# Quantised feed-forward of a decoder: a tile's maximum and inverse ahead of the row of the tile two before it, on VectorE

## The chip, the cores and the metric

One core of one Trainium2 chip runs the whole program, a decoder of two layers over 16 states. The metric is the device time of one execution in microseconds. The kernel before takes 1961.56 us, median of 3 runs (1961.15 to 1961.64). Time is spent on TensorE (PE; its weight loads are PEld), VectorE (DVE), ScalarE (ACT), GpSimd (POOL) and SyncE (SP), which each work through a queue of their own in order and meet at semaphores.

## What is computed

The decoder takes `x` of 16 states, each 256 positions x 256 features, through a latent attention, a cross attention, a quantised feed-forward, a state-space layer, a full cross attention and a second feed-forward, each followed by a residual and a layer norm. The change is in the third of these:

```python
def _weight_quant(w):
    scale = 1.0 / jnp.clip(jnp.mean(jnp.abs(w)), 1e-05)
    wq = jnp.clip(jnp.round(w * scale), -1.0, 1.0) / scale
...
def _act_quant(x):
    scale = 127.0 / jnp.clip(jnp.max(jnp.abs(x), axis=-1, keepdims=True), 1e-05)
    xq = jnp.clip(jnp.round(x * scale), -128.0, 127.0) / scale
...
def _bitlinear(x, w):
    return jnp.einsum('bsi,oi->bso', _act_quant(x), _weight_quant(w))
gate = jax.nn.silu(_bitlinear(x, w_gate))
up = _bitlinear(x, w_up)
return _bitlinear(gate * up, w_down)
...
x = _layernorm(x + _L0_ffn_ref(x, L0_ffn_w_gate, L0_ffn_w_up, L0_ffn_w_down), axis=-1)
```

The inner width is 1024. Each position (a row of 1024 hidden values) is quantised with its own largest magnitude, so the hidden values of a tile must all be there before the first can be rounded.

## The kernel before

`quantized_feed_forward` works through 32 tiles of 128 positions, numbered n; a state i has two, n = 2i (the even tile, t = 0) and n = 2i + 1 (the odd tile, t = 1). The weights lie quantised in SBUF as whole numbers. Buffers that a tile uses exist twice, by t (`gate`, `hidden`, `h_qT`, `h_max`, `h_inv`, `out_scale`) or by the parity of the state. In PSUM there is one place each for the gate product, the up product, the turned hidden values, the turned state and the output row `Y_BANK`. A tile goes through these steps:

- **POOL** `round_state` (L1186) rounds a state with the inverse of its own maximum; **PE** `turn_state` (L1084) turns it with 4 transposes; **ACT** `integers_of_state` (L1145) takes it out of PSUM.
- **PE** `gate_products` and `up_products` (both L1092, 4 matmuls each); **ACT** `gate_tile` (L1151) does the SiLU.
- **DVE** `hidden_product` (L1241) multiplies gate and up into `hidden`, 1024 wide.
- **DVE** `measure_hidden` takes the row maximum (L1246), makes the scale from it (L1248) and the inverse `h_inv` (L1250), with a drain of the engine's pipeline ahead of each.
- **POOL** `round_hidden` rounds the tile (L1206) with that inverse, then waits until the row of tile n - 2 is added and writes the output scale (L1209).
- **PE** `turn_hidden` (L1104) turns the rounded tile with 8 transposes; **ACT** `integers_of_hidden` (L1155) takes it out; **PE** `down_products` (L1110) makes the output row in `Y_BANK`, after the row before it has been taken out.
- **DVE** `add_row` (L1255) scales that row and adds the residual; behind an odd tile `moments` makes the statistics of the state's two rows (L1262, L1265).
- **POOL** `row_statistics` (L1197 to L1202) makes the reciprocal deviation and the offset of the norm; **ACT** `normalize` (L1161) writes the state.

The order on each engine is written out by hand. PE, for each tile n: turn tile n, up product of n + 2, gate product of n + 3, down product of n, and behind an even tile the turn of a state two ahead. POOL, for each state i:

```python
round_state(i + 2, e, i + 2)
round_hidden(TT * i + 1, 1)
scale_inputs(i + 2, e)
round_hidden(TT * i + 2, 0)
row_statistics(i, e)
```

DVE, for each tile: its product, then (from n = 2 on) `finish_row` of tile n - 2, which is `add_row` and behind an odd tile `moments`, then the measurement of tile n. The last two rows follow behind the loop. DMAs are few here: SyncE loads the next stage's weights and copies the weights of a later stage in the first half of the stage.

Of the kernel before, what the change touches and what calls it, by code (L numbers as in the profile page):

```python
# [13 lines left out]
P = 128  # L14
# [24 lines left out]
ALU = mybir.AluOpType  # L39
# [119 lines left out]
def tile_of(core, i, t):  # L159

    return core.X[:, i, t * D:(t + 1) * D]
# [874 lines left out]
def quantized_feed_forward(nc, core):  # L1036
# [4 lines left out]
    w_scale = core.quant_scale  # L1041
    TILES = B * TT
    with ExitStack() as mem:
        def sb(name, shape, dt=F32):
            return mem.enter_context(nc.sbuf_tensor(f"quant_{name}", shape, dt))

        def sem(name):
            return core.semaphore(f"quant_{name}")
# [3 lines left out]
        in_scale = sb("in_scale", [P, 2, 2, TT])  # L1052
        gate, hidden = sb("gate", [P, 2, INNER]), sb("hidden", [P, 2, INNER])
        h_qT = sb("h_qT", [P, 2, IT, P], BF16)
        h_max, h_scale, h_inv, out_scale = (sb(n, [P, 2]) for n in ("h_max", "h_scale", "h_inv", "out_scale"))

        out_scaled = sem("out_scaled")
        x_measured, x_rounded, x_turned, xT_ready, in_scaled = (sem(n) for n in ("x_measured", "x_rounded", "x_turned", "xT_ready", "in_scaled"))
        gate_raw, up_raw, gated, hidden_ready, h_measured, h_rounded = (sem(n) for n in ("gate_raw", "up_raw", "gated", "hidden_ready", "h_measured", "h_rounded"))
# [4 lines left out]
        def wide(b):  # L1064
            return ps[:, b:b + 2, :].rearrange("p b n -> p (b n)")
# [4 lines left out]
        with nc.Block() as block:  # L1070
            @block.sync
            def _(sp):
                for dst, src in core.ssm_loads:
                    sp.dma_start(dst, src).then_inc(core.ssm_in, 16)
                for dst, src in core.to_stage:
                    sp.dma_start(dst, src).then_inc(core.weights_staged, 16)
# [102 lines left out]
            @block.gpsimd  # L1179
            def _(pool):  # L1180
                def round_state(i, e, free):
                    pool.wait_ge(x_measured, 1 if i < B - 1 else 2)
                    if free is not None:
                        pool.wait_ge(x_turned, free)
                    for t in range(TT):
                        last = nc.gpsimd.tensor_scalar(x_round[:, t, :], tile_of(core, i, t), core.x_inv[:, i, t:t + 1], ROUND, ALU.mult, ALU.add)  # L1186
                    last.then_inc(x_rounded, 1)

                def scale_inputs(i, e):
                    for n in range(2):  # L1190
                        last = nc.gpsimd.tensor_scalar(in_scale[:, e, n], core.x_scale[:, i], w_scale[:, n:n + 1], None, ALU.mult)
                    last.then_inc(in_scaled, 1)

                def row_statistics(i, e):
                    tiles = slice(TT * e, TT * (e + 1))
                    pool.wait_ge(mean_ready, i + 1)
                    nc.gpsimd.tensor_tensor(core.shifted[:, tiles], core.moments[:, tiles, 1], core.eps[:, tiles], ALU.add)  # L1197
                    nc.gpsimd.tensor_tensor(core.minus_mean[:, tiles], core.zeros[:, tiles], core.moments[:, tiles, 0], ALU.subtract)
                    pool.drain()
                    nc.gpsimd.tensor_tensor(core.rstd[:, tiles], core.shifted[:, tiles], core.minus_half[:, tiles], ALU.pow)  # L1200
                    pool.drain()
                    nc.gpsimd.tensor_tensor(core.offset[:, tiles], core.minus_mean[:, tiles], core.rstd[:, tiles], ALU.mult).then_inc(rstd_ready, 1)  # L1202

                def round_hidden(n, t):
                    pool.wait_ge(h_measured, n + 1)
                    nc.gpsimd.tensor_scalar(hidden[:, t, :], hidden[:, t, :], h_inv[:, t:t + 1], ROUND, ALU.mult, ALU.add).then_inc(h_rounded, 1)  # L1206
                    if n >= 2:
                        pool.wait_ge(row_added, n)
                    nc.gpsimd.tensor_scalar(out_scale[:, t:t + 1], h_scale[:, t:t + 1], w_scale[:, 2:3], None, ALU.mult).then_inc(out_scaled, 1)  # L1209

                def pair_steps(j, last_pair):
                    for e in range(2):
                        i = 2 * j + e
                        if not last_pair:
                            round_state(i + 2, e, i + 2)
                        round_hidden(TT * i + 1, 1)
                        if not last_pair:
                            scale_inputs(i + 2, e)
                        if not (last_pair and e == 1):
                            round_hidden(TT * i + 2, 0)  # L1220
                        row_statistics(i, e)

                round_state(0, 0, None)
                scale_inputs(0, 0)
                round_state(1, 1, 1)
                scale_inputs(1, 1)
                round_hidden(0, 0)
                for j in range(STEPS):
                    pair_steps(j, j == STEPS - 1)

            @block.vector
            def _(dve):
                def scale_states(which):
                    nc.vector.tensor_scalar(core.x_scale[:, which], core.x_max[:, which], 1e-5, 1.0 / 127.0, ALU.max, ALU.mult)
                    dve.drain()
                    nc.vector.reciprocal(core.x_inv[:, which], core.x_scale[:, which]).then_inc(x_measured, 1)

                def hidden_product(n, e, t):
                    dve.wait_ge(gated, n + 1)
                    dve.wait_ge(up_raw, n + 1)  # L1240
                    nc.vector.scalar_tensor_tensor(hidden[:, t, :], wide(UP_BANK), in_scale[:, e, 1, t:t + 1], gate[:, t, :], ALU.mult, ALU.mult).then_inc(hidden_ready, 1)  # L1241

                def measure_hidden(t):
                    one = slice(t, t + 1)
                    dve.drain()
                    nc.vector.tensor_reduce(h_max[:, one], hidden[:, t, :], AX.X, ALU.max, apply_absolute_value=True)  # L1246
                    dve.drain()
                    nc.vector.tensor_scalar(h_scale[:, one], h_max[:, one], 1e-5, 1.0 / 127.0, ALU.max, ALU.mult)  # L1248
                    dve.drain()
                    nc.vector.reciprocal(h_inv[:, one], h_scale[:, one]).then_inc(h_measured, 1)  # L1250

                def add_row(n, i, e, t):
                    dve.wait_ge(down_raw, n + 1)
                    dve.wait_ge(out_scaled, n + 1)
                    nc.vector.scalar_tensor_tensor(core.rows[:, TT * e + t, :], ps[:, Y_BANK, 0:D], out_scale[:, t:t + 1],  # L1255
                                                   tile_of(core, i, t), ALU.mult, ALU.add).then_inc(row_added, 1)

                def moments(i, e):
                    tiles = range(TT * e, TT * (e + 1))
                    dve.drain()  # L1260
                    for n in tiles:
                        nc.vector.bn_stats(core.stats[:, n, :], core.rows[:, n, :])  # L1262
                    dve.drain()
                    for n in tiles:
                        last = nc.vector.bn_aggr(core.moments[:, n, :], core.stats[:, n, :])  # L1265
                    last.then_inc(mean_ready, 1)

                def finish_row(n):
                    i, t = divmod(n, TT)
                    add_row(n, i, i % 2, t)  # L1270
                    if t == TT - 1:
                        moments(i, i % 2)

                nc.vector.memset(first_row[:], 0.0).then_inc(row_added, 1)
                scale_states(slice(0, B - 1))
                nc.vector.tensor_reduce(core.x_max[:, B - 1], core.X[:, B - 1, :].rearrange("p (t d) -> p t d", d=D), AX.X, ALU.max, apply_absolute_value=True)
                dve.drain()
                scale_states(slice(B - 1, B))
                dve.wait_ge(in_scaled, 1)
                for n in range(TILES):  # L1280
                    i, t = divmod(n, TT)
                    if t == 0:
                        dve.wait_ge(in_scaled, i + 1)
                    hidden_product(n, i % 2, t)
                    if n >= 2:
                        finish_row(n - 2)
                    measure_hidden(t)
                for n in (TILES - 2, TILES - 1):
                    finish_row(n)

# [1208 lines left out]
```

## Time and profile before

| what | value |
|---|---|
| median of 3 runs | 1961.56 us (1961.15 to 1961.64) |
| the profiled execution's own time | 1956.64 us |
| its span, first to last instruction | 1954.9 us |
| mean granted TensorE clock over the span | 0.953 of full speed |
| busy over the span: PE, DVE, ACT, POOL | 90%, 59%, 47%, 24% |
| the quantised feed-forward in the span | about 836 to 997 us |
| its tiles on DVE: product, maximum, scale, inverse | 1.28, 1.22, 0.15, 0.16 us |
| its tiles elsewhere: rounding on POOL, SiLU and integers on ACT | 1.12, 1.11, 1.02 us |

An engine's time in one stretch, and what ended its idle time, are read from the trace of one execution. A time in square brackets behind an instruction is how long its engine was idle ahead of it, and the arrow names what it waited for. The clock is a share of full speed: 1.00 is 2.4 GHz and 0.50 is 1.2 GHz. Matmul ends are modelled and overlap the next matmul, so steps on PE are best taken from start to start.

### The profile page before, as it was taken

To read this page: it belongs to the slowest core of one execution; us is meant where nothing else is said; L and a number is where in the kernel's file an instruction comes from. 1 tells how busy PE (TensorE), PEld (TensorE's weight loads), DVE (VectorE), ACT (ScalarE), POOL (GpSimd) and SP (SyncE) were. 2 spreads that over 40 slices of the span, in tenths; PEclk is the share of its full clock that TensorE was granted. 3 is DMA by queue.
4 is the path that set the end of the run, shared out by engine and by line. 5 is a ranking of instruction groups with operands and counts; after the bars stand their busy time and mean duration, and the time that the engine had idled before them with its cause. 6 is when DMAs were issued, how large, how long until landed. Compare 5 with 4: busy or idle time off the path is not lost. (4 is left out here: it accounts for less than half of the span.)

```text
span 1954.9 us, 33206 instructions
## 1 busy us (share of the span) xinstructions
PE 1757.7 (90%) x12378; PEld 1458.8 (75%) x12378; DVE 1159.0 (59%) x2316; ACT 925.6 (47%) x1742; POOL 471.9 (24%) x777
## 2 busy tenths in 40 slices
PE   2799999966999999878859969979999999999997
PEld 2677777745777787645549969958888888888886
DVE  4567777744677777568847869844345253452532
ACT  2377777642655565556637646633133131331311
POOL 3533443001121312045527745400000000000000
PEclk7699999978999999989959989989999999999999
DMA  4966665518877777070000024240001010010000
GB/s 152 205 134 134 142 152 135 104 27 216 180 157 181 169 154 156 7 245 23 1 1 2 2 95 141 82 149 12 12 22 33 1 33 11 22 33 1 22 19 15
DMA packets 107315, 165.09 MB, mean 84 GB/s; under 512 B 13808, under 2 KB 85872, under 8 KB 102768
## 3 DMA queue, kind: packets, MB, share of 16 engines
q1 hardware_dynamic: 102032, 158.73, 32.4%
q10 hardware_dynamic: 5120, 4.20, 1.1%
q8 instruction: 101, 1.65, 0.4%
q14 instruction: 62, 0.51, 0.1%
HBM read 116.23 MB, written 54.00 MB: 87 GB/s over the span
## 5 line engine op out<-in xcount | busy, mean ns | idle before, releaser
L2213 ACT ACTIVATE ffn_hidden_slots<-ps,ffn_sh 128x512 f32<-128x512 f32 x128 | 88.0, 688 | 424.2 <-PE ps L2099 424.2
L2099 PE MATMUL ps<-ffn_uT_hi,h 128*128 128x512 f32 x512 | 200.4, 391 | 2.3 <-DVE ffn_uT_lo L2256 2.3
L2099 PE MATMUL ps<-ffn_gT_hi,ffn_h 128*128 128x512 f32 x512 | 200.0, 391 | 2.0 <-DVE ffn_gT_lo L2269 2.0
L2099 PE MATMUL ps<-ffn_gT_lo,ffn_h 128*128 128x512 f32 x512 | 200.1, 391 | 0.0
L2099 PE MATMUL ps<-ffn_uT_lo,h 128*128 128x512 f32 x512 | 199.9, 390 | 0.0
L649 ACT ACTIVATE cross_probs<-ps 128x512 f32<-128x512 f32 x192 | 114.9, 600 | 99.9 <-PE ps L459 61.5
L148 POOL TENSOR_TENSOR shifted<-moments,eps 128x4 f32<-128x4 f32 x8 | 1.6, 200 | 659.4 <-DVE moments L2289 659.4
L649 ACT ACTIVATE latent_probs<-ps 128x512 f32<-128x512 f32 x192 | 115.4, 602 | 85.9 <-PE ps L459 41.7
L888 DVE TENSOR_REDUCE latent_neg_max<-ps 128x2 f32<-128x512 f32 (+1 forms) x192 | 129.7, 682 | 43.9 <-PE ps L438 30.8
L2267 DVE CAST ffn_hT_hi<-ffn_hidden_slots 128x512 fp32r<-128x512 f32 x64 | 27.4, 427 | 195.3 <-ACT ffn_hidden_slots L2213 195.3
L888 DVE TENSOR_REDUCE cross_neg_max<-ps 128x2 f32<-128x512 f32 (+1 forms) x192 | 129.2, 682 | 12.7 <-PE ps L438 12.4
L438 PE MATMUL ps<-keys,queries 96*128 96x512 f32 x256 | 124.9, 489 | 0.0
L459 PE MATMUL ps<-queries,keys 128*128 128x256 f32 x512 | 123.9, 323 | 0.0
L2099 PEld LDWEIGHTS ps<-ffn_uT_hi,h 128*128 128x128 f32 x512 | 96.2, 188 | 21.8 <-DVE ffn_uT_lo L2256 2.7
L2099 PEld LDWEIGHTS ps<-ffn_gT_hi,ffn_h 128*128 128x128 f32 x512 | 96.3, 188 | 21.2 <-DVE ffn_gT_lo L2269 2.4
L2099 PEld LDWEIGHTS ps<-ffn_uT_lo,h 128*128 128x128 f32 x512 | 96.4, 188 | 19.1
L2099 PEld LDWEIGHTS ps<-ffn_gT_lo,ffn_h 128*128 128x128 f32 x512 | 96.4, 188 | 18.9
L2267 DVE CAST ffn_gT_hi<-ffn_hidden_slots 128x512 fp32r<-128x512 f32 x64 | 27.4, 427 | 136.4 <-ACT ffn_hidden_slots L2213 136.4
L2099 PE MATMUL ps<-ffn_xT_hi,w 128*128 128x512 f32 x256 | 100.8, 394 | 2.4 <-DVE ffn_xT_lo L2244 2.4
L2099 PE MATMUL ps<-ffn_xT_lo,w 128*128 128x512 f32 x256 | 100.6, 393 | 0.0
L454 PE MATMUL ps<-queries,keys 128*128 128x128 f32 x512 | 95.6, 309 | 0.0
L810 POOL TENSOR_TENSOR shifted<-moments,eps 128x2 f32<-128x2 f32 x32 | 16.0, 501 | 303.0 <-DVE moments L947 303.0
(430 smaller groups left out, 5295.3 us busy)
## 6 DMA issues: line engine op xcount, KB each, us to landing
latent_split<-latent_qk_hi SPq DMA_DIRECT2D x16, 512.0 KB, 3.5
latent_split<-latent_qk_lo SPq DMA_DIRECT2D x16, 512.0 KB, 4.5
queries<-latent_split SPq DMA_DIRECT2D x32, 256.0 KB, 5.7
keys<-latent_split SPq DMA_DIRECT2D x32, 256.0 KB, 7.3
cross_split<-cross_qk_hi SPq DMA_DIRECT2D x16, 512.0 KB, 3.6
cross_split<-cross_qk_lo SPq DMA_DIRECT2D x16, 512.0 KB, 4.9
queries<-cross_split SPq DMA_DIRECT2D x32, 256.0 KB, 4.8
keys<-cross_split SPq DMA_DIRECT2D x32, 256.0 KB, 6.2
```

Of the source, the lines that this page charges most:

```text
L148: nc.gpsimd.tensor_tensor(core.shifted[:, 0:tiles], core.moments[:, 0:tiles, 1], core.eps[:, 0:tiles], ALU.add)
L438: last = nc.tensor.matmul(halved(b), q[0:2 * ROWS, p, P:S], k[0:2 * ROWS, p], start=False, stop=True, skip_group_check=True)
L454: last = nc.tensor.matmul(quarters(b)[:, m, :], k[:, p, a, P:S], q[:, p, P:S], start=False, stop=True, skip_group_check=True)
L459: last = nc.tensor.matmul(halved(b)[:, a, :], k[:, p, a, 0:P], q[:, p, :], start=False, stop=True, skip_group_check=True)
L649: nc.scalar.activation(probs[:, q % 2, "ABC".index(step), :], ps[:, SECOND_RING + ring[step, i, g] % 2, :], ACT.Exp, scale=scale).then_inc ...
L810: nc.gpsimd.tensor_tensor(core.shifted[:, tiles], core.moments[:, tiles, 1], core.eps[:, tiles], ALU.add)
L888: nc.vector.tensor_reduce(out, scores, AX.X, ALU.max, negate=True).then_inc(max_taken, 1)
L2099: last = nc.tensor.matmul(out_ap, a, b, start=start and n == 0, stop=stop and n == 1, **kw)
L2213: nc.scalar.activation(hidden_slots[:, n % 2], ps[:, HIDDEN_BANK + o % 4, :], ACT.Gelu, scale=scales[:, o:o + 1]).then_inc(activated, 1)
L2267: nc.vector.tensor_copy(target[0][:, o], hidden_slots[:, n % 2])
```

## The change

In the loop over tiles on DVE, `measure_hidden` moves ahead of `finish_row(n - 2)`. As a tile's scale is now written before the row of tile n - 2 has used the scale in its place, `h_scale` gets four columns instead of two and is indexed by n modulo 4, on DVE and on POOL.

```diff
-        h_max, h_scale, h_inv, out_scale = (sb(n, [P, 2]) for n in ("h_max", "h_scale", "h_inv", "out_scale"))
+        h_max, h_inv, out_scale = (sb(n, [P, 2]) for n in ("h_max", "h_inv", "out_scale"))
+        h_scale = sb("h_scale", [P, 4])
...
-                    nc.gpsimd.tensor_scalar(out_scale[:, t:t + 1], h_scale[:, t:t + 1], w_scale[:, 2:3], None, ALU.mult).then_inc(out_scaled, 1)
+                    nc.gpsimd.tensor_scalar(out_scale[:, t:t + 1], h_scale[:, n % 4:n % 4 + 1], w_scale[:, 2:3], None, ALU.mult).then_inc(out_scaled, 1)
...
-                def measure_hidden(t):
-                    one = slice(t, t + 1)
+                def measure_hidden(n, t):
+                    one, scale = slice(t, t + 1), slice(n % 4, n % 4 + 1)
...
                     hidden_product(n, i % 2, t)
+                    measure_hidden(n, t)
                     if n >= 2:
                         finish_row(n - 2)
-                    measure_hidden(t)
```

On DVE, the piece of the queue for one state in the loop, before: an odd tile's product, the row of the tile two before it, the statistics, and then the odd tile's maximum, scale and inverse; behind them the next even tile.

```order
L1241 SCALAR_TENSOR_TENSOR quant_hidden<-ps,quant_in_scale,quant_gate 128x1024
L1255 SCALAR_TENSOR_TENSOR rows<-ps,quant_out_scale,state 128x256
L1262 BN_STATS stats<-rows 128x6 x2
L1265 BN_AGGR moments<-stats 128x2 x2
L1246 TENSOR_REDUCE quant_h_max<-quant_hidden 128x1
L1248 TENSOR_SCALAR quant_h_scale<-quant_h_max 128x1
L1250 RECIPROCAL quant_h_inv<-quant_h_scale 128x1
L1241 SCALAR_TENSOR_TENSOR quant_hidden<-ps,quant_in_scale,quant_gate 128x1024
L1255 SCALAR_TENSOR_TENSOR rows<-ps,quant_out_scale,state 128x256
L1246 TENSOR_REDUCE quant_h_max<-quant_hidden 128x1
L1248 TENSOR_SCALAR quant_h_scale<-quant_h_max 128x1
L1250 RECIPROCAL quant_h_inv<-quant_h_scale 128x1
```

The same piece in the changed kernel, whose lines stand one further down in the file:

```order
L1242 SCALAR_TENSOR_TENSOR quant_hidden<-ps,quant_in_scale,quant_gate 128x1024
L1247 TENSOR_REDUCE quant_h_max<-quant_hidden 128x1
L1249 TENSOR_SCALAR quant_h_scale<-quant_h_max 128x1
L1251 RECIPROCAL quant_h_inv<-quant_h_scale 128x1
L1256 SCALAR_TENSOR_TENSOR rows<-ps,quant_out_scale,state 128x256
L1263 BN_STATS stats<-rows 128x6 x2
L1266 BN_AGGR moments<-stats 128x2 x2
L1242 SCALAR_TENSOR_TENSOR quant_hidden<-ps,quant_in_scale,quant_gate 128x1024
L1247 TENSOR_REDUCE quant_h_max<-quant_hidden 128x1
L1249 TENSOR_SCALAR quant_h_scale<-quant_h_max 128x1
L1251 RECIPROCAL quant_h_inv<-quant_h_scale 128x1
L1256 SCALAR_TENSOR_TENSOR rows<-ps,quant_out_scale,state 128x256
```

Maximum, scale and inverse have moved directly behind the product in both tiles; the row, and behind the odd tile the statistics, stand behind them.

On POOL the order is the same in both kernels. From the variance steps of one state, which use DVE's `moments`, to the rounding of the next even tile, in the changed kernel:

```order
L1198 TENSOR_TENSOR shifted<-moments,eps 128x2
L1199 TENSOR_TENSOR minus_mean<-zeros,moments 128x2
L1201 TENSOR_TENSOR rstd<-shifted,minus_half 128x2
L1203 TENSOR_TENSOR offset<-minus_mean,rstd 128x2
L1187 TENSOR_SCALAR quant_x_round<-state,x_inv 128x256 x2
L1207 TENSOR_SCALAR quant_hidden<-quant_hidden,quant_h_inv 128x1024
L1210 TENSOR_SCALAR quant_out_scale<-quant_h_scale,quant_scale 128x1
L1192 TENSOR_SCALAR quant_in_scale<-x_scale,quant_scale 128x2 x2
L1207 TENSOR_SCALAR quant_hidden<-quant_hidden,quant_h_inv 128x1024
```

Nothing has moved there: the first `quant_hidden` is the odd tile's rounding, and the steps that need `moments` stand ahead of it.

## Rows read from the trace of the kernel before

**Rows 1.** Stretches, one state: length; PE, PEld, DVE, ACT, POOL busy; granted clock; DMA.

```profile
887.37:896.43 9.06, 7.82 (x52) 5.24 (x52) 7.47 (x15) 5.81 (x7) 5.46 (x13) 1.00 0.00 1
```

**Rows 2.** Waits, 855 to 978 us: engine, line waited for, total us, times, longest.

```profile
POOL shifted L1197 <- DVE moments L1265: 33.6, 14, 2.8
...
POOL quant_hidden L1206 <- DVE quant_h_inv L1250: 14.3, 15, 2.3
```

**Rows 3.** Instructions in order of time on POOL: start, us, what, [idle before].

```profile
887.28 1.12 POOL L1206 TENSOR_SCALAR quant_hidden<-quant_hidden,quant_h_inv 128x1024 f32<-128x1024 f32 x1
...
890.06 1.12 POOL L1206 TENSOR_SCALAR quant_hidden<-quant_hidden,quant_h_inv 128x1024 f32<-128x1024 f32 x1 [0.84 <-DVE quant_h_inv L1250]
...
893.93 0.19 POOL L1197 TENSOR_TENSOR shifted<-moments,eps 128x2 f32<-128x2 f32 x1 [2.48 <-DVE moments L1265]
...
895.45 0.93 POOL L1186 TENSOR_SCALAR quant_x_round<-state,x_inv 128x256 f32<-128x256 f32 x2
896.35 1.12 POOL L1206 TENSOR_SCALAR quant_hidden<-quant_hidden,quant_h_inv 128x1024 f32<-128x1024 f32 x1
...
985.76 1.12 POOL L1206 TENSOR_SCALAR quant_hidden<-quant_hidden,quant_h_inv 128x1024 f32<-128x1024 f32 x1 [0.25 <-DVE quant_h_inv L1250]
```

**Rows 4.** Instructions in order of time on PE, the same state.

```profile
888.46 1.09 PE L1104 MATMUL ps<-ident,quant_hidden 128*128 128x128 f32 x8 [0.44 <-POOL quant_hidden L1206]
889.39 1.03 PE L1092 MATMUL ps<-quant_up_w,quant_x_qT 128*128 128x512 bf16 x4
...
891.12 1.04 PE L1110 MATMUL ps<-quant_down_w,quant_h_qT 128*128 128x256 bf16 x8
891.99 1.04 PE L1104 MATMUL ps<-ident,quant_hidden 128*128 128x128 f32 x8
...
894.59 1.04 PE L1110 MATMUL ps<-quant_down_w,quant_h_qT 128*128 128x256 bf16 x8
896.43 0.66 PE L1084 MATMUL ps<-ident,quant_x_round 128*128 128x128 f32 x4 [0.81 <-POOL quant_x_round L1186]
897.53 1.09 PE L1104 MATMUL ps<-ident,quant_hidden 128*128 128x128 f32 x8 [0.44 <-POOL quant_hidden L1206]
```

**Rows 5.** Instructions in order of time on DVE, the odd tile of that state.

```profile
890.52 1.28 DVE L1241 SCALAR_TENSOR_TENSOR quant_hidden<-ps,quant_in_scale,quant_gate 128x1024 f32<-128x1024 f32 x1 [0.56 <-PE ps L1092]
892.19 0.48 DVE L1255 SCALAR_TENSOR_TENSOR rows<-ps,quant_out_scale,state 128x256 f32<-128x256 f32 x1 [0.38 <-PE ps L1110]
...
893.60 0.25 DVE L1265 BATCH_NORM_AGGREGATE moments<-stats 128x2 f32<-128x6 f32 x2
893.93 1.22 DVE L1246 TENSOR_REDUCE quant_h_max<-quant_hidden 128x1 f32<-128x1024 f32 x1
...
895.46 0.16 DVE L1250 RECIPROCAL quant_h_inv<-quant_h_scale 128x1 f32<-128x1 f32 x1
```

**Rows 6.** Instructions in order of time on DVE, the first two tiles.

```profile
843.92 1.28 DVE L1241 SCALAR_TENSOR_TENSOR quant_hidden<-ps,quant_in_scale,quant_gate 128x1024 f32<-128x1024 f32 x1 [6.49 <-ACT quant_gate L1151]
...
846.82 0.16 DVE L1250 RECIPROCAL quant_h_inv<-quant_h_scale 128x1 f32<-128x1 f32 x1
846.93 1.28 DVE L1241 SCALAR_TENSOR_TENSOR quant_hidden<-ps,quant_in_scale,quant_gate 128x1024 f32<-128x1024 f32 x1
```

**Rows 7.** Instructions in order of time on PE, the end of the stage.

```profile
984.57 1.03 PE L1110 MATMUL ps<-quant_down_w,quant_h_qT 128*128 128x256 bf16 x8 [1.20 <-ACT quant_h_qT L1155]
986.93 1.97 PE L1104 MATMUL ps<-ident,quant_hidden 128*128 128x128 f32 x8 [1.33 <-POOL quant_hidden L1206]
```

**Rows 8.** Stretches with pauses of PE: in the cross attention, and this stage's end.

```profile
454.40:457.80 3.40, 1.89 (x14) 1.51 (x13) 0.69 (x1) 0.58 (x1) 0.00 (x0) 1.00 0.92 135
...
988.00:997.00 9.00, 2.77 (x13) 1.52 (x11) 1.49 (x5) 2.12 (x3) 1.27 (x4) 0.50 0.00 0
```

**Rows 9.** Instructions in order of time on PE: ahead of that stretch, and the stage's start.

```profile
452.93 0.39 PE L58 MATMUL ps<-cross_xT_hi,cross_w_q_hi 128*128 128x256 f32 x1 [1.40 <-DVE cross_xT_lo L900]
...
841.00 1.91 PE L1092 MATMUL ps<-quant_up_w,quant_x_qT 128*128 128x512 bf16 x4
```

More of the change, by code:

```diff
@@ L1247, in measure_hidden @@
                     dve.drain()
-                    nc.vector.tensor_scalar(h_scale[:, one], h_max[:, one], 1e-5, 1.0 / 127.0, ALU.max, ALU.mult)
+                    nc.vector.tensor_scalar(h_scale[:, scale], h_max[:, one], 1e-5, 1.0 / 127.0, ALU.max, ALU.mult)
                     dve.drain()
-                    nc.vector.reciprocal(h_inv[:, one], h_scale[:, one]).then_inc(h_measured, 1)
+                    nc.vector.reciprocal(h_inv[:, one], h_scale[:, scale]).then_inc(h_measured, 1)
                 def add_row(n, i, e, t):
```

## The prediction, made before the changed kernel was run

> **What bounds the kernel now.** The chain of waits on the page was read first. It covers only the last third of the program and says nothing of the stage that is changed, so that stage has to be read from its own stretch. The stretches view then shows what a steady turn looks like: a turn handles one state, that is two tiles, and in 9.06 us no engine is full. TensorE, the busiest, has 7.82 us by its modelled ends, VectorE 7.47, GpSimd 5.46 [rows 1]. So a loop of waits through several engines sets the period, and the waits view names it: GpSimd waits 33.6 us, 14 times, for VectorE's `moments`, more than any other wait in the stage, while its wait for the inverse `h_inv` makes 14.3 us [rows 2].
>
> The instructions in order of time close the loop. GpSimd starts the odd tile's rounding at 887.28 and again at 896.35, a period of 9.07 us [rows 3]. The 1.12 us rounding lets TensorE turn the tile at 888.46, the up product of the next odd tile follows at 889.39 and the down product at 891.12 [rows 4]. VectorE's product of that next odd tile starts at 890.52, held by the up product. The row of the tile two before it starts at 892.19, held for 0.38 us by the down product; the statistics end at 893.60 + 0.25 = 893.85 [rows 5]. GpSimd, which has waited 2.48 us for just that, starts at 893.93, finishes the state's variance steps, rounds a state at 895.45 and only then rounds the odd tile at 896.35 [rows 3]. Nothing in this circle has slack: TensorE stands idle 0.81 us before the state's turn and 0.44 us before the tile's, both times for GpSimd [rows 4].
>
> The point for this change is in the same rows. The odd tile's inverse is ready at 895.46 + 0.16 = 895.62 [rows 5], 0.73 us before GpSimd can use it at 896.35. GpSimd's wait for `moments` comes first in its queue, and the rounding of the odd tile is behind it.
>
> **The change, part by part.** No instruction is added or removed. On VectorE three small steps and their drains move ahead of the row. In the odd tile the row's 0.48 us and the statistics behind it move back; in the even tile only the row.
>
> *Odd tile.* Before, the row starts 892.19 - 890.52 = 1.67 us after the product starts [rows 5]. After, the maximum, scale and inverse stand between. The trace has this sequence already: the first two tiles have no row, and from the first product's start at 843.92 to the next instruction's start at 846.93, which waited for nothing, it is 3.01 us [rows 6]. The down product, which let the row start after 1.67 us, is long done by then and holds nothing. So the row, the statistics and GpSimd's whole queue come 3.01 - 1.67 = **1.34 us later in every turn**, and the period becomes 10.41 us. It counts for states 0 to 14, whose statistics lie behind an odd tile's measurement: 15 x 1.34 = 20.1 us. State 15's rows are finished after the loop, in the old order.
>
> The gain that stands against it: by the first tiles' rows the inverse ends 846.82 + 0.16 - 843.92 = 3.06 us after the product's start [rows 6], so the odd one comes at 893.58, some 2.0 us sooner than 895.62. It waits in GpSimd's queue for the `moments`, which are later, so I cost it at nothing. Only at the end does it show: before the last tile's rounding GpSimd waits 0.25 us for the inverse alone [rows 3], and this goes: -0.25 us.
>
> *Even tile.* The inverse comes sooner by the row's 0.48 us and its drain, about 0.56 us. GpSimd's wait for it, 0.84 us, falls [rows 3], but its rounding ended at 890.06 + 1.12 = 891.18 before too, and TensorE turned that tile at 891.99, behind its down product [rows 3, 4]. The 0.81 us of slack grow; nothing is gained. The even row starts 3.01 us after its product, which now follows the statistics where the odd maximum stood [rows 5]: at 893.93 + 3.01 = 896.94 in the time of the old turn. The odd tile's down product, which must wait for it, is issued 9.07 us after 891.12, at 900.19. That wait stays hidden.
>
> *What is late next.* The even tile's down product needs the odd row, now finished at 892.67 + 1.34 = 894.01. TensorE reaches that product at 894.59 [rows 4], with 0.58 us to spare. GpSimd's output scale now waits for a row that VectorE does right behind the inverse (0.48 us), while GpSimd is busy rounding for 1.12 us; no wait. The wider `h_scale` costs nothing: the instructions are of the same shapes, and no DMA moves.
>
> *TensorE's clock.* The pause before the state's turn grows from 0.81 to 2.15 us, with 0.44 us behind it. The trace doesn't show such a loop, so this is bounded from both sides. At the lower end the granted clock stays at 1.00, as in the steady turns [rows 1], and as in the stretch from 454.40 to 457.80, right behind a pause of 1.40 us at 452.93, with TensorE busy 1.89 us of 3.40 [rows 8, 9]: 0 us. At the other end every turn begins at the lower level: the eight transposes take 1.97 us instead of 1.09 and the four up products 1.91 instead of 1.03 [rows 4, 7, 9], 0.88 + 0.88 = 1.76 us on the loop, 15 x 1.76 = 26 us. The nearest row in kind is the stage's end. After pauses of 1.20 and 1.33 us round one down product the transposes ran slow, and the granted clock of the stretch behind them is 0.50 [rows 7, 8]. There the work between the pauses was thinner than it will be in the loop, where 7 us of dense work follow each pause. I take that some turns lose part of it and most lose nothing: 4 us, which is two to three of the fifteen in full. A clock below 1.00 cannot make the loop shorter, so there is no gain to bound.
>
> **The sum**, against the profiled execution's 1956.64 us (1.7 us more than its span): 20.1 - 0.25 + 4 = +23.9, so 1980.5 us. That execution lies 4.92 us under the median of the three runs, 1961.56, and the change is the same in both: **about 1985 us** as a median.
>
> **The rivals.**
>
> *The clock falls in every turn.* +20 + 26 gives 1961.56 + 46 = about 2007 us. For it: the fall at the stage's end after pauses shorter than 2.15 us. Against it: the held clock at 454 to 457. [...] Chance 0.08.
>
> *The inverse is what the loop waits for, and the kernel gets faster.* If GpSimd reached the odd tile's rounding before its inverse, that is if the statistics were in before the inverse with more than the 1.5 us of variance steps and 0.9 us of state rounding to spare, the 2.0 us would come off each turn, as far as TensorE allows: it is idle 0.81 + 0.44 = 1.25 us in a turn, so 15 x 1.25 = 19 us at most, about 1943 us. Against it stands the order of GpSimd's queue, the same in both kernels, and its 2.48 us wait for `moments` in a turn where it doesn't wait for the odd inverse at all. Chance 0.04.
>
> *The 1.34 us are absorbed.* If the down product held the row much longer than 0.38 us, or GpSimd's `moments` had slack before TensorE needs the tile, the order would not matter and the time would stay at 1961. TensorE's 0.81 and 0.44 us idle directly behind GpSimd speak against any slack. Chance 0.04.
>
> **How the numbers follow.** The forecast has 0.84. Its own parts: with the clock held throughout it gives 1961.56 + 19.9 = 1981.4, and with half of the 26 us lost 1994.5. The four executions shown lie between 1956.64 and 1961.64, so I allow 2.5 us under the first. Range 1979 to 1994; it leaves out the rivals and the tails of the forecast. Slower by over 0.2% (3.9 us, about what a measurement of this kernel can tell from no change) 0.92, same 0.04, faster 0.04.
>
> **What would show each step.** Right: a period of about 10.4 us between roundings of odd tiles; VectorE's row 3.0 us behind the odd product with no idle time before it; GpSimd's wait for `moments` growing by 1.3 us in each turn and its wait for the inverse of even tiles shrinking; TensorE idle over 2 us before the state's turn. The clock's part is right if the granted clock in the stage falls to the lower level in a few turns only. Wrong: a period of 9.1 us or less, GpSimd idle before the odd rounding for `h_inv`, or no row of transposes near 1.97 us inside the loop.

## The result, and the profile after

The changed kernel takes 1982.59 us, median of 4 runs (1982.07 to 1984.46), against 1961.36 us for the kernel before in the runs set against it: a ratio of 1.0117, 95% interval 1.0098 to 1.0135. It is slower, by about 21 us, inside the range and 2.4 us under the forecast. The profiled execution has 1982.07 us, 25.4 more than the one of before.

In order of time on GpSimd, around two turns of the loop (start, us, what, [idle before]), and GpSimd's steps on the `moments` of state 0 (858.10) and of state 13 (1001.38):

```profile
858.10 0.20 POOL L1198 TENSOR_TENSOR shifted<-moments,eps 128x2 f32<-128x2 f32 x1 [4.06 <-DVE moments L1266]
...
890.24 0.20 POOL L1198 TENSOR_TENSOR shifted<-moments,eps 128x2 f32<-128x2 f32 x1 [5.56 <-DVE moments L1266]
...
894.60 1.12 POOL L1207 TENSOR_SCALAR quant_hidden<-quant_hidden,quant_h_inv 128x1024 f32<-128x1024 f32 x1
...
900.67 0.20 POOL L1198 TENSOR_TENSOR shifted<-moments,eps 128x2 f32<-128x2 f32 x1 [4.67 <-DVE moments L1266]
...
902.19 0.94 POOL L1187 TENSOR_SCALAR quant_x_round<-state,x_inv 128x256 f32<-128x256 f32 x2
903.11 1.12 POOL L1207 TENSOR_SCALAR quant_hidden<-quant_hidden,quant_h_inv 128x1024 f32<-128x1024 f32 x1
...
912.92 0.20 POOL L1198 TENSOR_TENSOR shifted<-moments,eps 128x2 f32<-128x2 f32 x1 [6.51 <-DVE moments L1266]
...
1001.38 0.20 POOL L1198 TENSOR_TENSOR shifted<-moments,eps 128x2 f32<-128x2 f32 x1 [6.10 <-DVE moments L1266]
```

These answer to [rows 3]. From 890.24 to 900.67 a turn has 10.43 us, where it had 9.07. The even rounding at 894.60 waits for nothing any more, and the time that it gained has gone into the wait for `moments`: 4.67 us instead of 2.48, which is the 1.34 us of lateness and the 0.84 us by which GpSimd was done sooner. The next turn, to 912.92, has 12.25 us. In order of time on VectorE, the odd tile of the first of the two:

```profile
895.93 1.28 DVE L1242 SCALAR_TENSOR_TENSOR quant_hidden<-ps,quant_in_scale,quant_gate 128x1024 f32<-128x1024 f32 x1 [2.38 <-PE ps L1093]
...
898.83 0.16 DVE L1251 RECIPROCAL quant_h_inv<-quant_h_scale 128x1 f32<-128x1 f32 x1
898.93 0.48 DVE L1256 SCALAR_TENSOR_TENSOR rows<-ps,quant_out_scale,state 128x256 f32<-128x256 f32 x1
```

Against [rows 5], the row starts 3.00 us after its product instead of 1.67, with no idle time ahead of it. The inverse is ready at 898.99, and GpSimd uses it at 903.11: 4.1 us of lead that nothing takes up. In order of time on TensorE, across the boundary of the two turns and at the start of the one behind them:

```profile
900.00 1.04 PE L1111 MATMUL ps<-quant_down_w,quant_h_qT 128*128 128x256 bf16 x8
903.19 0.66 PE L1085 MATMUL ps<-ident,quant_x_round 128*128 128x128 f32 x4 [2.15 <-POOL quant_x_round L1187]
904.29 1.97 PE L1105 MATMUL ps<-ident,quant_hidden 128*128 128x128 f32 x8 [0.44 <-POOL quant_hidden L1207]
...
916.55 1.09 PE L1105 MATMUL ps<-ident,quant_hidden 128*128 128x128 f32 x8 [0.44 <-POOL quant_hidden L1207]
```

The pause of 0.81 us [rows 4] is 2.15 us. Behind it, at 904.29, the eight transposes take 1.97 us, as at the end of the stage before [rows 7]; a turn later they take 1.09 again. Stretches of those two turns, and of 140 us of the loop (length; PE, PEld, DVE, ACT, POOL busy; granted clock; DMA):

```profile
893.87:904.29 10.42, 7.77 (x52) 5.24 (x53) 7.40 (x14) 5.81 (x8) 5.46 (x13) 0.98 0.00 1
904.29:916.55 12.26, 9.09 (x52) 6.22 (x53) 7.39 (x14) 5.85 (x8) 5.46 (x13) 0.87 0.01 2
...
860.00:1000.00 140.00, 107.69 (x652) 71.33 (x666) 93.20 (x177) 74.48 (x90) 69.40 (x152) 0.93 0.17 53
```

The longer turn is the one with the lower granted clock; before, the steady turns had 1.00 [rows 1].

### The profile page after: what moved, and what is told of

Its sections match the earlier page's. It is cut to its first block and busy times, and to the rows that moved or that the text cites. A ratio compares the mean times of both kernels' runs of the same rounds, so it can differ in the third digit from the quotient of the medians.

```text
span 1980.3 us, 33111 instructions
## 1 busy us (share of the span) xinstructions
PE 1760.4 (89%) x12283; PEld 1457.9 (74%) x12378; DVE 1158.5 (59%) x2316; ACT 926.7 (47%) x1742; POOL 472.4 (24%) x777
```

## The experiments

Nine kernels were run, each set against the kernel before on the same chip. Theory L is the prediction's: the odd tile's measurement holds up the statistics, GpSimd waits for these ahead of the odd rounding, and TensorE's longer pause costs clock. All edits are shown against the changed kernel.

**Which tile costs.** Only even tiles, or (with `t == 1`) only odd tiles, are measured ahead of the row:

```diff
-                    measure_hidden(n, t)
+                    if t == 0:
+                        measure_hidden(n, t)
                     if n >= 2:
                         finish_row(n - 2)
+                    if not (t == 0):
+                        measure_hidden(n, t)
```

> Only the even tiles are measured ahead of the row; odd tiles keep the old order. Theory L (the odd tile's measurement delays the state's statistics, GpSimd waits for them ahead of the odd rounding, 1.34 us a turn, and TensorE's longer pauses cost some clock on top): no change from before, 1957 to 1962 us, a period of 9.07 us, GpSimd's wait for the even inverse down from 0.84 us by about 0.56. Rival R (the later even row, which frees the one place for output rows, is what costs): half of the 21 us or more, above 1970 us.

> Only the odd tiles are measured ahead of the row; even tiles keep the old order. Theory L: the whole loss of the change, 1980 to 1986 us, quiet turns of 10.41 us and some turns longer by 0.9 to 1.9 us where the granted clock fell. Rival R (the later even row costs): near the kernel before, below 1970 us.

Even tiles alone: 1956.33 us, ratio 0.9989 (0.9979 to 0.9999). Odd tiles alone: 1982.82 us, ratio 1.0114 (1.0100 to 1.0129), all of the change's loss. Rival R, the later even row as the cost, falls. Even tiles alone come out just under the 1957 to 1962 us expected. In that kernel's trace the stage takes 995.02 - 845.23 = 149.79 us from VectorE's first product to GpSimd's last `moments`, where it took 993.74 - 843.92 = 149.82, so the 2 us between the medians are not earned in the stage. In order of time on GpSimd, even tiles alone:

```profile
895.22 0.19 POOL L1198 TENSOR_TENSOR shifted<-moments,eps 128x2 f32<-128x2 f32 x1 [2.87 <-DVE moments L1266]
...
900.04 1.12 POOL L1207 TENSOR_SCALAR quant_hidden<-quant_hidden,quant_h_inv 128x1024 f32<-128x1024 f32 x1 [0.46 <-DVE quant_h_inv L1251]
...
904.28 0.19 POOL L1198 TENSOR_TENSOR shifted<-moments,eps 128x2 f32<-128x2 f32 x1 [2.85 <-DVE moments L1266]
```

The turn is 9.06 us. GpSimd's wait for the even inverse is 0.46 us instead of 0.84, so it came 0.38 us sooner (expected: 0.56), and GpSimd only waits longer for `moments`.

**What the clock costs.** TensorE's pause is filled with matmuls whose result the next turn overwrites; this adds work that the computation does not use:

```diff
+                def fill_pause():
+                    for c in range(6):
+                        nc.tensor.matmul(ps[:, XT_BANK, :], down_w[:, c, 0:P], gate_w[:, 0, 0:BANK], start=True, stop=True)
...
                             if t == 0 and not last_pair:
+                                fill_pause()
                                 turn_state(2 * j + e + 2)
```

> The changed kernel, with six matmuls of 512 columns into the idle bank of the turned state ahead of each state's turn in the loop (14 times, their result is overwritten by the turn), so that TensorE's pause is about as long as before the change. Theory L with its clock part: the granted clock stays at 1.00 in the loop, every turn takes 10.4 us, and the time is 1978 to 1981 us, 2 to 5 under the change. If the long turns have another cause than the clock: they stay, and the time is 1982 us or more.

1977.11 us, ratio 1.0097 (1.0081 to 1.0113): by medians 5 to 6 us less than the change and the odd-only kernel, by doing more, where 2 to 5 was expected. Two of its six executions, at 1981.9 and 1982.0 us, lie among those of the odd-only kernel, so the time is less certain than the clock in the trace. Its loop in one stretch, and the pause in order of time on TensorE:

```profile
860.00:1000.00 140.00, 119.42 (x754) 77.05 (x766) 99.42 (x188) 77.42 (x95) 74.27 (x163) 1.00 0.16 54
```

```profile
904.25 0.66 PE L1085 MATMUL ps<-ident,quant_x_round 128*128 128x128 f32 x4 [0.84 <-POOL quant_x_round L1192]
905.34 1.09 PE L1109 MATMUL ps<-ident,quant_hidden 128*128 128x128 f32 x8 [0.44 <-POOL quant_hidden L1212]
```

The granted clock is 1.00, and TensorE's pause is 0.84 us, where it was 0.81 before the change. The turns take 10.39 to 10.42 us, but for two of 10.75 us, and the long ones of the changed kernel are gone. What is left of the loss, 1977.11 - 1958.34 = 18.8 us, is the order's own, with what the filling itself costs.

**Where the loop closes.** GpSimd's variance steps go behind the odd tile's rounding; VectorE keeps the changed order, or (second kernel) has the old one back:

```diff
                         round_hidden(TT * i + 1, 1)
+                        if i >= 1:
+                            row_statistics(i - 1, 1 - e)
                         if not last_pair:
                             scale_inputs(i + 2, e)
                         if not (last_pair and e == 1):
                             round_hidden(TT * i + 2, 0)
-                        row_statistics(i, e)
+                        else:
+                            row_statistics(i, e)
```

> The changed kernel, with GpSimd's variance steps of state i - 1 moved from ahead of the rounding of the next state and of the odd tile to behind the odd tile's rounding. Theory L (it is GpSimd's place in the queue that turns the early inverse into a loss): the loop through the statistics opens, the early inverse can be used, and the time falls below the kernel before, about 1950 us (10 to 12 us less), a period near 8.3 us. Rival Q (the later row itself, or VectorE's own work, sets the turn): no better than the change, about 1981 us.

> VectorE in the old order (row and statistics ahead of the measurement), GpSimd's variance steps behind the odd tile's rounding as in the run that fell to 1943 us. If GpSimd's order alone made that gain: about 1943 us again. Theory L (the early inverse and GpSimd's order need each other): the odd rounding now waits for an inverse that comes behind row and statistics, and the odd tile's integers on ScalarE stand behind a norm that waits for the late variance steps; slower than before, 1965 to 1975 us.

With the changed VectorE order: 1942.69 us, ratio 0.9910 (0.9896 to 0.9924), 15.7 us faster than before. With the old one: 1966.91 us, ratio 1.0053 (1.0039 to 1.0066). So the same edit of VectorE's queue is a loss of 21 us under GpSimd's old order and a gain of some 24 us under the new. In order of time, with the old VectorE order, what the turn now waits for on GpSimd, ScalarE and TensorE:

```profile
888.77 1.12 POOL L1207 TENSOR_SCALAR quant_hidden<-quant_hidden,quant_h_inv 128x1024 f32<-128x1024 f32 x1 [3.94 <-DVE quant_h_inv L1254]
...
891.70 1.09 ACT L1162 ACTIVATE state<-rows,offset,rstd 128x256 f32<-128x256 f32 x2 [1.94 <-POOL offset L1203]
...
893.84 1.03 PE L1111 MATMUL ps<-quant_down_w,quant_h_qT 128*128 128x256 bf16 x8 [1.07 <-ACT quant_h_qT L1156]
```

The odd rounding waits 3.94 us for the inverse behind row and statistics, and the turn is 9.66 us. With the changed order the gain was larger than expected, a turn of 7.95 us instead of 8.3. One turn on VectorE in order of time, from even product to even product:

```profile
884.31 1.28 DVE L1245 SCALAR_TENSOR_TENSOR quant_hidden<-ps,quant_in_scale,quant_gate 128x1024 f32<-128x1024 f32 x1
885.67 1.22 DVE L1250 TENSOR_REDUCE quant_h_max<-quant_hidden 128x1 f32<-128x1024 f32 x1
...
887.30 0.48 DVE L1259 SCALAR_TENSOR_TENSOR rows<-ps,quant_out_scale,state 128x256 f32<-128x256 f32 x1
887.70 1.28 DVE L1245 SCALAR_TENSOR_TENSOR quant_hidden<-ps,quant_in_scale,quant_gate 128x1024 f32<-128x1024 f32 x1
889.06 1.22 DVE L1250 TENSOR_REDUCE quant_h_max<-quant_hidden 128x1 f32<-128x1024 f32 x1
...
890.69 0.48 DVE L1259 SCALAR_TENSOR_TENSOR rows<-ps,quant_out_scale,state 128x256 f32<-128x256 f32 x1
891.26 0.76 DVE L1266 BATCH_NORM_STATS2 stats<-rows 128x6 f32<-128x256 f32 x2
892.09 0.25 DVE L1269 BATCH_NORM_AGGREGATE moments<-stats 128x2 f32<-128x6 f32 x2
892.26 1.28 DVE L1245 SCALAR_TENSOR_TENSOR quant_hidden<-ps,quant_in_scale,quant_gate 128x1024 f32<-128x1024 f32 x1
```

No row has idle time in brackets: VectorE works from one step to the next, 7.95 us a turn, and sets the turn now.

**Two variants of the faster kernel.** ScalarE's norm moves behind the odd tile (`if t == 1 and i >= 1`), and in the second VectorE also measures only odd tiles first:

> The changed VectorE order, GpSimd's variance steps behind the odd rounding, and ScalarE's norm of state i - 1 moved from behind the even tile to behind the odd tile, so that the odd tile's integers don't stand behind it. If the 0.41 us that TensorE waits for the odd integers in a turn of 7.95 us come from there, they go: 1936 to 1942 us, period 7.5 to 7.8 us. If TensorE's own 7.4 us are the bound or another wait takes the place: 1942 to 1944 us, no difference.

> As the run with the norm behind the odd tile, but on VectorE only the odd tiles are measured ahead of the row. Theory L: the even tile's place matters little, within 4 us of that run either way. If the early even inverse is needed once the loop through the statistics is open: 5 us or more slower than it.

1940.91 us, ratio 0.9915 (0.9901 to 0.9929), and 1939.69 us, ratio 0.9908 (0.9894 to 0.9923). Both have turns of 7.95 us, as VectorE's work is the same. The first lies in the range expected if the odd tile's integers held the turn, but not for that reason: TensorE's wait of 0.41 us for them is gone, one of 0.30 us for VectorE's `rows` has come in its place, and the turn is no shorter. The intervals of the three faster kernels overlap; none is shown to be the best.

**Only the statistics late.** VectorE's order is product, row, measurement, statistics, with GpSimd as before; then the same with eight filling matmuls a turn:

```diff
-                    measure_hidden(n, t)
                     if n >= 2:
-                        finish_row(n - 2)
+                        add_row(n - 2, i - 1, (i - 1) % 2, t)
+                    measure_hidden(n, t)
+                    if n >= 2 and t == TT - 1:
+                        moments(i - 1, (i - 1) % 2)
```

> VectorE's order is product, row, measurement, statistics; GpSimd in the order of the kernel before. The row is as early as before, only the statistics are behind the measurement. Theory L (what counts is when the statistics reach GpSimd): they come 1.7 to 1.8 us later than before in each turn, more than in the change, so 1985 to 1995 us. Rival R (a late row, which holds the one place for output rows, is what costs): near the kernel before, below 1970 us.

> The run with the row ahead of the measurement and the statistics behind it took 2001.8 us, 44 over the kernel before, though its quiet turns are only 10.85 us, 1.78 over 9.07 (15 x 1.78 = 27 us). Here eight matmuls of 512 columns fill TensorE's pause ahead of each state's turn in the loop. If the other 17 us are the clock: every turn takes 10.8 to 10.9 us and the time is 1982 to 1988 us. If the long turns have another cause: above 1995 us.

2001.80 us, ratio 1.0224 (1.0210 to 1.0239), where 1985 to 1995 was expected; filled, 1985.94 us, ratio 1.0146 (1.0125 to 1.0166). In order of time on VectorE, an odd tile of the unfilled kernel in a quiet turn, and TensorE's pause behind it:

```profile
879.00 1.28 DVE L1242 SCALAR_TENSOR_TENSOR quant_hidden<-ps,quant_in_scale,quant_gate 128x1024 f32<-128x1024 f32 x1 [2.39 <-PE ps L1093]
880.67 0.48 DVE L1256 SCALAR_TENSOR_TENSOR rows<-ps,quant_out_scale,state 128x256 f32<-128x256 f32 x1 [0.38 <-PE ps L1111]
...
883.85 0.25 DVE L1266 BATCH_NORM_AGGREGATE moments<-stats 128x2 f32<-128x6 f32 x2
```

```profile
886.68 0.66 PE L1085 MATMUL ps<-ident,quant_x_round 128*128 128x128 f32 x4 [2.58 <-POOL quant_x_round L1187]
```

The row starts 1.67 us behind its product, as before the change, and the `moments` end 5.10 us behind it instead of 3.33. So it is the statistics' lateness that counts, with the row as early as ever. The quiet turn is 10.85 us, 1.78 more than 9.07. The expectation missed the clock: the loop's stretch, unfilled and then filled, reads

```profile
860.00:1000.00 140.00, 103.05 (x587) 67.44 (x596) 86.93 (x166) 67.24 (x82) 64.38 (x143) 0.88 0.19 61
```

```profile
860.00:1000.00 140.00, 121.67 (x757) 77.15 (x768) 95.28 (x181) 74.48 (x91) 70.50 (x156) 1.00 0.19 61
```

With the clock held, the loss is 1985.94 - 1958.91 = 27.0 us, the 15 x 1.78 = 27 us of the later statistics.

## Why the prediction was right, and where it was off

*What bounds the loop.* Shown: the circle through `moments`, GpSimd's queue and TensorE. Opening it at GpSimd turned the loss into a gain; delaying the statistics alone made a loss of the size worked out.

*The odd tile, 20.1 us, and the end, -0.25 us.* From the first product to the first `moments` it is 858.10 - 843.06 = 15.04 us, where it was 857.63 - 843.92 = 13.71: 1.33 us. The quiet turn is 10.42 us (10.41 predicted). The turn to state 14 went from 8.07 to 9.50 us (+1.43), the last one from 9.78 to 9.51 (-0.27). That makes 1.33 + 13 x 1.35 + 1.43 - 0.27 = 20.0 us against 19.85. The filled kernel's 18.8 us agree as nearly as medians allow.

*The even tile, nothing.* Shown by itself: the stage keeps its 149.8 us. The shorter wait was mis-sized, 0.38 for 0.56 us in that kernel and the whole 0.84 us in the changed one, with no effect on the time. The wait for `moments` therefore grew by 2.19 us and not by the 1.3 that was named as a sign.

*The clock, 4 us.* The mechanism was right and this term was too small. The 13 turns from 858.10 to 1001.38 take 143.28 us, 7.8 more than 13 x 10.42 = 135.5, and 7.5 of these lie in six turns. Two or three of the fifteen turns were to lose the price of a whole one; those six began with transposes of 1.14 to 1.97 us, every second turn from 882 on. Why it is every second turn is not shown. In the filled kernel's trace the same 13 turns take 135.98 us, 7.3 less. Its first filling, 1.30 us from 851.64 to 852.94, stands where TensorE had no pause, so some 6.0 us are left, the 5 to 6 us of the medians.

The medians hide the miss, and that the forecast came within 2.4 us is partly luck: 20.0 + 7.5 is 27.5 us in the stage, while the profiled pair differs by 25.4 us and the medians by 21.2. In the traces the changed kernel is 0.86 us sooner at the stage's first product (843.06 for 843.92) and some 1.2 us faster behind the stage's last `moments`, in places that the change does not touch. The rest is the spread of the kernel before, 1954.2 to 1963.1 us in later runs; what these few microseconds come from is not resolved.

*The rivals.* "The clock falls in every turn" did not come; it fell in six of the 13. The Trainium skill ("TensorE: Matmul & The Clock Gate", section "HAM oscillation — how this bites in real kernels") tells of a loop that waits about 3 to 5 us for a DMA in every turn and starts each turn's matmuls at the slow level. Here pauses of 2.15 to 2.50 us, shorter than those, were enough in every second turn, and with the pause at 2.58 us, in the kernel with the statistics late, 9 of 13 turns were longer than 11.5 us. "The inverse is what the loop waits for" was wrong for GpSimd's order as it stands. Its price, up to 19 us, is close to the 15.7 us gained once that order is changed, but by chance: it was worked out from TensorE's idle time, and there VectorE sets the turn. "The 1.34 us are absorbed" did not come: the quiet turn grew by 1.35 us.

## What to carry to other kernels

Before a step is moved forward on one engine, follow its result to the instruction that uses it, and look at what stands ahead of that instruction in the other engine's queue: an early result behind a wait that has become later is worth nothing, and the lateness is paid. Such edits belong in pairs; here VectorE's edit is +1.2% by itself, GpSimd's +0.5%, and both together -0.9%. When a pause of TensorE grows, add a term for the clock, and measure it by filling the pause.

## What the runs showed of the hardware

The granted clock fell behind pauses of 2.15 us (once 2.50) and 0.44 us in a 10.4 us turn, in every second turn from 882 us on; such turns are 0.9 to 1.8 us longer. The length of the pause alone does not decide it: behind one of 2.51 us in the same loop, ahead of 916.55, the transposes took 1.09 us. Matmuls that compute nothing of use held the clock at 1.00 and made two kernels faster, by some 5.5 us (1977.11 against 1982.6 to 1982.8) and 16 us (1985.94 against 2001.80).
